# Second convolution of a graph stage as three filters: odd taps on a sum, tap differences on each half of the tokens

### Which function is being tuned?

```python
xc = jnp.transpose(x, (0, 2, 1))                       # x: (32, 256, 128)
h = jax.nn.relu(_bn(_conv1d(xc, conv1_w, 0), bn1_g, bn1_b, bn1_m, bn1_v))
h = _bn(_conv1d(h, conv2_w, 8), bn2_g, bn2_b, bn2_m, bn2_v)      # 17 taps, padding 8
x_conv = jnp.transpose(jax.nn.relu(h + xc), (0, 2, 1))
...
x_in = jnp.concatenate([x_conv, x_nmp], axis=-1)
gi = x_in @ w_ih.T + b_ih
```

### What does the change do?

There are again three filters with 9, 8 and 9 taps, in another form. With B the odd taps applied to the sum of the two halves (8 taps, p_both), odd tokens are B plus 9 differences of taps on the odd half (p_odd), and even tokens are B plus 9 differences on the even half (p_even). All three have 256 columns now. The order on TensorE is p_odd, distances, p_both, p_even. VectorE writes scale * B + x to both halves in one instruction of 512 columns and adds each of the other two with one instruction of 256; ScalarE's copy is gone. GpSimd prepares two sets of differences. The split weights are 8, 9 and 9 blocks of 128 columns (before: 17 and 9). In the first step VectorE's split of the first difference set stands ahead of the split of h1.

```diff

...
@@ -159,19 +159,18 @@
     EVEN, ODD = (TAPS + 1) // 2, TAPS // 2
     PAD = TAPS // 2
     M = N // 2
-    MS = M + EVEN - 1
-    MP = MS + 2
+    MS = M + ODD - 1
+    MP = MS + 3
     INNER = slice(PAD // 2, PAD // 2 + M)
-    ME = M + 2
     L0, R0, KD = (0, 64), (32, 96), 27
         ph = Phase(nc, ctx, "g_")
         sb, pair, sem = ph.sb, ph.pair, ph.sem
         conv1 = pair("conv1", [P, P])
-        conv2 = pair("conv2", [P, TAPS * P])
-        tap_sums = sb("tap_sums", [P, EVEN * P])
-        conv2s = pair("conv2s", [P, EVEN * P])
+        conv2 = pair("conv2", [P, ODD * P])
+        gaps_o, gaps_e = sb("gaps_o", [P, EVEN * P]), sb("gaps_e", [P, EVEN * P])
+        conv2o, conv2e = pair("conv2o", [P, EVEN * P]), pair("conv2e", [P, EVEN * P])
         w_lr = pair("w_lr", [P, G * P])
         w_msg = sb("w_msg", [P, P])
         w_ih = pair("w_ih", [P, 2 * 3 * P])
...
@@ -229,14 +226,14 @@
         hT = sb("hT", [P, S])
         p_conv2 = ph.psum("p_conv2", [P, S])
-        p_sum, p_Bo = (p_conv2[:, k * G * M:(k + 1) * G * M].rearrange("p (g m) -> p g m", g=G) for k in range(2))
+        p_odd, p_both = (p_conv2[:, k * G * M:(k + 1) * G * M].rearrange("p (g m) -> p g m", g=G) for k in range(2))
         p_msg = p_conv2
         p_nmp = ph.psum("p_nmp", [P, S])
         p_lr = p_nmp[:, 0:N]
         p_xT = ph.psum("p_xT", [P, S])
         p_conv1 = p_xT
         p_dist = ph.psum("p_dist", [P, G, 2, N])
-        p_Ae = p_dist[:, 1].rearrange("p a n -> p (a n)")[:, 0:G * ME].rearrange("p (g m) -> p g m", g=G)
+        p_even = p_dist[:, 1].rearrange("p a n -> p (a n)")[:, 0:G * M].rearrange("p (g m) -> p g m", g=G)
         p_back = p_dist[:, 0, :, :].rearrange("p a b -> p (a b)")
         p_r = ph.psum("p_r", [P, S])
         p_z = ph.psum("p_z", [P, S])
...
@@ -330,9 +327,11 @@
                 if isinstance(s.t, int) and s.t == 0:
                     pool.wait_ge(w_in[CONV2], 16)
                     taps = stages[CONV2][:].rearrange("p (k d) -> p k d", k=TAPS)
-                    sums = tap_sums[:].rearrange("p (k d) -> p k d", k=EVEN)
-                    pool.tensor_tensor(sums[:, 0:ODD], taps[:, 0:2 * ODD:2], taps[:, 1:2 * ODD:2], ALU.add).then_inc(sums_ready, 1)
-                    pool.tensor_copy(sums[:, ODD], taps[:, 2 * ODD]).then_inc(sums_ready, 1)
+                    for_odd, for_even = (t_[:].rearrange("p (k d) -> p k d", k=EVEN) for t_ in (gaps_o, gaps_e))
+                    pool.tensor_tensor(for_odd[:, 0:ODD], taps[:, 0:2 * ODD:2], taps[:, 1:2 * ODD:2], ALU.subtract).then_inc(gaps_ready, 1)
+                    pool.tensor_copy(for_odd[:, ODD], taps[:, 2 * ODD]).then_inc(gaps_ready, 1)
+                    pool.tensor_tensor(for_even[:, 1:EVEN], taps[:, 2:TAPS:2], taps[:, 1:2 * ODD:2], ALU.subtract).then_inc(gaps_ready, 1)
+                    pool.tensor_copy(for_even[:, 0], taps[:, 0]).then_inc(gaps_ready, 1)
                 if a.live():
                     need(pool, t1_ready, a.t + 1)
...
@@ -364,6 +363,10 @@
             def high_part(k):
                 act.wait_ge(w_in[k], 16)
+                if k == CONV2:
+                    odd_taps = stages[k][:].rearrange("p (k d) -> p k d", k=TAPS)[:, 1:2 * ODD:2]
+                    act.activation(conv2.hi[:].rearrange("p (k d) -> p k d", k=ODD), odd_taps, ACT.Copy).then_inc(w_hi, 1)
+                    return
                 act.activation(weights[k][0].hi[:], stages[k][:], ACT.Copy).then_inc(w_hi, 1)
             for k in range(FIRST):
...
@@ -373,9 +376,6 @@
             def body(s):
                 b = s.back(1)
                 if b.live():
-                    act.wait_ge(conv2_done, 2 * b.t + 1)
-                    need(act, conv_summed, 3 * b.t)
-                    act.activation(Bo[:], p_Bo, ACT.Copy).then_inc(Bo_ready, 1)
                     act.wait_ge(nmp_done, b.t + 1)
                     act.activation(nm.hi[:], p_nmp[:], ACT.Copy).then_inc(nmp_hi, 1)
                 if s.live():
...
@@ -408,8 +408,9 @@
                     for h in (h1f, h1.hi):
                         act.activation(h[:, :, :, INNER], p1, ACT.Relu, bias=scales[:, 2:3], scale=scales[:, 0:1]).then_inc(h1_hi_f, 1)
                     if isinstance(s.t, int) and s.t == 0:
-                        act.wait_ge(sums_ready, 2)
-                        act.activation(conv2s.hi[:], tap_sums[:], ACT.Copy).then_inc(w_hi, 1)
+                        for n, (dst, src) in enumerate(((conv2o, gaps_o), (conv2e, gaps_e))):
+                            act.wait_ge(gaps_ready, 2 * (n + 1))
+                            act.activation(dst.hi[:], src[:], ACT.Copy).then_inc(w_hi, 1)
                         act.wait_ge(q_ready, 1)
                         act.activation(q_hi[:], q[:], ACT.Copy).then_inc(q_hi_ready, 1)
                         act.wait_ge(hs_ready, 1)
...
@@ -490,17 +491,16 @@
                     dve.wait_ge(x_in[s.p], 16 * (s.u + 1))
                     layer_norm_stats(dve, X, s, stats, mv, stats_done, mv_done)
                 if b.live():
-                    dve.wait_ge(conv2_done, 2 * (b.t + 1))
-                    dve.wait_ge(Bo_ready, b.t + 1)
-                    dve.tensor_tensor(even[:], p_Ae[:, :, 0:M], Bo[:], ALU.add).then_inc(conv_summed, 1)
-                    dve.tensor_tensor(odd[:], p_Ae[:, :, 1:1 + M], Bo[:], ALU.add).then_inc(conv_summed, 1)
-                    dve.wait_ge(conv_summed, 3 * b.t + 2)
-                    dve.tensor_tensor(odd[:], p_sum, odd[:], ALU.subtract).then_inc(conv_summed, 1)
+                    dve.wait_ge(conv2_done, 2 * b.t + 1)
                     dve.wait_ge(x_hi_f, 2 * (b.t + 1))
                     v4, x4 = (r.rearrange("p (g m e) -> p e g m", g=G, e=2) for r in (v[:], xf[:, b.p]))
-                    for e, (y, count) in enumerate(((even, 1), (odd, 3))):
-                        dve.wait_ge(conv_summed, 3 * b.t + count)
-                        dve.scalar_tensor_tensor(out=v4[:, e], in0=y[:], scalar=scales[:, 1:2], in1=x4[:, e], op0=ALU.mult, op1=ALU.add).then_inc(v_ready, 1)
+                    both = p_both.rearrange("p g (a m) -> p a g m", a=1).broadcast_to([P, 2, G, M])
+                    dve.scalar_tensor_tensor(out=v4, in0=both, scalar=scales[:, 1:2], in1=x4, op0=ALU.mult, op1=ALU.add).then_inc(both_scaled, 1)
+                    dve.wait_ge(both_scaled, b.t + 1)
+                    for e, p_y in ((1, p_odd), (0, p_even)):
+                        if e == 0:
+                            dve.wait_ge(conv2_done, 2 * (b.t + 1))
+                        dve.scalar_tensor_tensor(out=v4[:, e], in0=p_y, scalar=scales[:, 1:2], in1=v4[:, e], op0=ALU.mult, op1=ALU.add).then_inc(v_ready, 1)
                     dve.wait_ge(nmp_hi, b.t + 1)
                     need(dve, n_done, b.t)
                     dve.tensor_tensor(nm.lo[:], p_nmp[:], nm.hi[:].bitcast(F32), ALU.subtract).then_inc(nmp_split, 1)
...
@@ -510,7 +510,11 @@
                     dve.tensor_tensor(xs.lo[:, a.p], p_xT[:], xs.hi[:, a.p].bitcast(F32), ALU.subtract).then_inc(x_split, 1)
                 if first:
                     dve.wait_ge(w_hi, FIRST + 1)
-                    dve.tensor_tensor(conv2.lo[:], stages[CONV2][:], conv2.hi[:].bitcast(F32), ALU.subtract).then_inc(w_split_rest, 1)
+                    odd_taps = stages[CONV2][:].rearrange("p (k d) -> p k d", k=TAPS)[:, 1:2 * ODD:2]
+                    conv_hi, conv_lo = (t_[:].rearrange("p (k d) -> p k d", k=ODD) for t_ in (conv2.hi, conv2.lo))
+                    dve.tensor_tensor(conv_lo, odd_taps, conv_hi.bitcast(F32), ALU.subtract).then_inc(w_split_rest, 1)
+                    dve.wait_ge(w_hi, FIRST + 2)
+                    dve.tensor_tensor(conv2o.lo[:], gaps_o[:], conv2o.hi[:].bitcast(F32), ALU.subtract).then_inc(w_split_rest, 1)
                     dve.wait_ge(h1_hi_f, 2)
                     dve.tensor_tensor(h1.lo[:, :, :, INNER], h1f[:, :, :, INNER], h1.hi[:, :, :, INNER].bitcast(F32), ALU.subtract).then_inc(h1_split, 1)
                 if b.live():
...
@@ -530,8 +534,8 @@
                     bb = b_msg[:].rearrange("p (a d) -> p a d", a=1).broadcast_to([P, T, P])
                     dve.tensor_tensor(mb[:], p_msg[:].rearrange("p (t d) -> p t d", t=T), bb, ALU.add).then_inc(msg_biased, 1)
                     if first:
-                        dve.wait_ge(w_hi, FIRST + 2)
-                        dve.tensor_tensor(conv2s.lo[:], tap_sums[:], conv2s.hi[:].bitcast(F32), ALU.subtract).then_inc(w_split_rest, 1)
+                        dve.wait_ge(w_hi, FIRST + 3)
+                        dve.tensor_tensor(conv2e.lo[:], gaps_e[:], conv2e.hi[:].bitcast(F32), ALU.subtract).then_inc(w_split_rest, 1)
                     else:
                         dve.wait_ge(h1_hi_f, 2 * (a.t + 1))
                         dve.tensor_tensor(h1.lo[:, :, :, INNER], h1f[:, :, :, INNER], h1.hi[:, :, :, INNER].bitcast(F32), ALU.subtract).then_inc(h1_split, 1)
...
@@ -548,7 +552,7 @@
                         dve.wait_ge(msg_hi_f, 2)
```

(30 more changed lines are left out.)

### What does the profiler show before the change?

One profiled execution on the slowest core, in us unless ns is written; L12 is line 12 of the kernel. 1 busy time (PEld: TensorE's weight loads), 2 busy tenths in 40 slices (PEclk: granted clock), 3 DMA queues, 4 the chain that ended last, 5 costly groups with the idle time before them and its releaser, 6 DMA issues. The chain is left out here.

```text
span 1095.1 us, 23331 instructions
## 1 busy us (share of the span) xinstructions
PE 970.5 (89%) x6792; PEld 855.9 (78%) x6792; DVE 769.1 (70%) x2044; ACT 671.3 (61%) x1451; POOL 503.7 (46%) x512
## 2 busy tenths in 40 slices
PE   4999999999999578999999959873399999799997
PEld 3988988998898335766766848762399999799997
DVE  5777877787776668999999758988265555355553
ACT  4566556546655469888898628871255555355553
POOL 5232223222321027877778544667244444244454
PEclk9999999999999799999999989975699999899999
DMA  5311221131110022233333039724345443333331
GB/s 182 98 49 49 67 77 48 48 96 48 48 38 1 25 82 78 78 78 78 78 78 65 14 98 313 224 96 139 93 134 146 123 125 108 87 95 97 96 96 49
DMA packets 82408, 99.15 MB, mean 91 GB/s; under 512 B 9243, under 2 KB 68258, under 8 KB 82186
## 3 DMA queue, kind: packets, MB, share of 16 engines
q1 hardware_dynamic: 72122, 74.24, 24.9%
q0 software_dynamic: 8752, 21.25, 5.6%
q10 hardware_dynamic: 1440, 2.50, 0.7%
HBM read 72.33 MB, written 27.02 MB: 91 GB/s over the span
## 5 line engine op out<-in xcount | busy, mean ns | idle before, releaser
L1855 PE MATMUL e_p_y<-w,e_gT 128*128 (+1 forms) x852 | 118.2, 275 | 0.0
L1800 DVE TENSOR_TENSOR e_g<-e_sl,e_p_h 128x342 f32<-128x342 f32 x142 | 72.6, 511 | 61.9 <-ACT e_sl L1766 53.2
L1752 POOL DMA_INDIRECT sorted_scratch<-e_xg x71 | 69.0, 972 | 91.2 <-DVE e_xg L1810 86.9
L1770 ACT ACTIVATE e_gT<-e_p_gx 128x384 f32<-128x384 f32 x142 | 69.6, 490 | 64.4 <-PE e_p_gx L1845 64.4
L1750 POOL DMA_INDIRECT out<-e_xg x71 | 68.9, 970 | 87.3 <-DVE e_xg L1810 79.9
L1766 ACT ACTIVATE e_sl<-e_p_h 128x342 f32<-128x342 f32 x142 | 64.9, 457 | 70.0 <-PE e_p_h L89 70.0
L1855 PEld LDWEIGHTS e_p_y<-w,e_gT 128*128 128x128 f32 (+1 forms) x852 | 106.1, 191 | 0.4 <-issue 0.4
L87 PE MATMUL e_p_h<-w_hi,e_xT_hi 128*128 x284 | 104.9, 369 | 1.5 <-DVE e_g L1800 0.8
L1804 DVE TENSOR_TENSOR e_xT_lo<-e_p_gx,e_xT_hi 128x128 fp32r<-128x128 f32 x142 | 41.4, 292 | 84.6 <-ACT e_xT_hi L1774 84.0
L1011 DVE SCALAR_TENSOR_TENSOR m_c<-m_p_x,m_vecs,m_c 128x506 f32<-128x506 f32 (+2 forms) x144 | 95.5, 735 | 3.8 <-ACT m_c L875 3.8
L88 PE MATMUL e_p_h<-w_lo,e_xT_hi 128*128 x284 | 92.6, 326 | 0.0
(11 more groups left out here) (387 smaller groups left out, 3277.6 us busy)
## 6 DMA issues: line engine op xcount, KB each, us to landing
e_xg<-sorted_scratch SPq DMA_DIRECT2D x142, 130.0 KB, 2.1
m_cum<-cum_scratch SPq DMA_DIRECT2D x16, 1024.0 KB, 7.8
g_adjT<-in_adjT SPq DMA_DIRECT2D x16, 512.0 KB, 3.9
g_adj<-in_adj SPq DMA_DIRECT2D x16, 512.0 KB, 5.0
c_adjT<-in_adjT SPq DMA_DIRECT2D x16, 512.0 KB, 6.7
x_tokens<-in_x SPq DMA_DIRECT2D x16, 256.0 KB, 5.0
sorted_scratch<-nothing SPq DMA_DIRECT2D x2, 1040.0 KB, 9.6
sorted_scratch<-nothing SPq DMA_DIRECT2D x12, 130.0 KB, 3.0
```

The costliest lines, as they stand in the source:

```text
L1752: sent = pool.indirect_dma_start(sorted_dram[1], home, xg[:, b], None, bounds_check=ROWS - 1, oob_is_err=False)
L1770: act.activation(gT[:, c % D3], p_gx[i % 2][:, 0:len(CH)], ACT.Copy).then_inc(q["gT_ready"], 1)
L1800: dve.tensor_tensor(g[:, i % D3], sl[:, i % 2], p_h3[i % 2][:, 0:HP], ALU.mult).then_inc(q["g_ready"], 1)
L1855: last = pe.matmul(p_y[d % 2][:, 0:P], gT[0:r, d % D3, k], w2k[:, bass.ts(e, P)], start=k == 0, stop=k == len(CH) - 1)
```

### How long did it take before?

| What | us |
|---|---|
| Median of 3 runs (lowest, highest) | 1097.49 (1097.17, 1101.68) |
| The profiled execution, its own time | 1096.82 |
| Its span in the profile | 1095.1 |
| TensorE matmul busy, from 100 to 200 us of the span (graph stage) | 99.41 |
| VectorE busy, same stretch | 76.99 |
| ScalarE busy, same stretch | 60.81 |
| TensorE's idle time ahead of its first long convolution | 1.49 |
| VectorE combining ops, mean of one: even, odd, odd minus, then two scale-and-add of 256 | 0.42, 0.41, 0.42, 0.48, 0.48 |
| VectorE scale-and-add of 512 columns, mean of one: costliest (L561), other ones (L472) | 1.08, 0.69 |

### What did the forecast say?

TensorE was taken to bound the graph stage; + 2.2 us late start - 0.8 us narrower matmuls = + 1.4 us, plus something for a slower clock, gave 1099.1 us, no measurable change; range 1097.0 to 1102.0 us.

### Did it help?

Change in run time: +0.50%.

The changed kernel takes 1103.52 us (median of 15 runs, 1102.37 to 1107.17), the kernel before 1098.66 us beside it (15 runs, 1096.76 to 1101.68). The ratio is 1.0050, with a 95% interval of 1.0039 to 1.0061: 4.9 us slower by the medians, where 1.4 us had been summed up and "no measurable change" said.

What follows compares the result with a forecast made beforehand.

Steps and rivals of the forecast that it cites:

- What bounds the stage: Graph stage: TensorE bounds it, busy 99.41 of 100 us; 78 matmuls per step stay, 27 narrower ones save 0.8 us.
- The work taken off VectorE and ScalarE: Combining in each step: two of five VectorE instructions and one ScalarE copy go, off the path; the rest becomes idle time.
- The feared instruction of 512 columns: VectorE's combining: at twice 1.08 us it would delay TensorE some 0.3 us in each of 16 steps, for 1105 us.
- The late start: First step: TensorE's first long convolution starts near 23.8 us instead of 21.61, 2.2 us later, and everything behind it shifts.
- what the longer pause does to TensorE's clock: First step, after some 3.7 us idle instead of 1.49: "something" added for a slower clock, on top of + 1.4 us.

### Why was the prediction wrong?

**The cause.** The changed kernel is 0.50% slower (1103.52 against 1098.66 us) because in the first step the split of a new set of weights stands ahead of the work that TensorE waits for. TensorE starts its first long convolution 2.14 us later, and stands idle for 4.0 instead of 1.5 us ahead of it; behind that longer pause its matmuls start every 0.21 instead of 0.12 us, in both traces. With the split moved into idle time the changed kernel took 1.0006 of the time of the kernel before (0.9993 to 1.0018); the kernel before with nothing but the late split took 1.0042 of its time (1.0027 to 1.0057). So the order of the splits, and not the new form of the filters, is what costs most.

**What bounds the stage: right.** TensorE sets the steps, and its 78 matmuls per step stayed 78. The prediction expected to save 0.8 us over 16 steps, as 27 of them fall from 260 to 256 columns. The traces show 297.96 and 297.95 us for 14 steps before, 297.24 and 297.26 us after: 0.7 us, or 0.05 us per step.

**The work taken off VectorE and ScalarE: right.** Two combining instructions and one copy less per step are worth nothing that can be seen, as VectorE waits at that place for ScalarE's copy of the messages. In the step at 140 us that wait grew from 0.34 to 0.62 us. The feared instruction of 512 columns with a doubled input and an output of stride two took 0.75 us, within the range of 0.69 to 1.08 that its neighbours had given.

**The late start: right in kind and size.** The prediction read 2.2 us off the order of the first step (ScalarE's high part until 21.0 us, then 1.34, 0.8 and 0.68 us on VectorE). From the message product, TensorE's work just ahead, to the first long convolution the traces show 3.40 us before and 5.54 after, twice each: 2.14 us.

**The step that failed: what the longer pause does to TensorE's clock.** The prediction mentioned a slower clock after some 3.7 us of idle time and gave it some 0.2 us: a sum of 1.4 us and a forecast of 1.6. This is the term that was mis-sized. In the first trace of the changed kernel the granted clock behind the pause is 0.50 (1.2 GHz) from 24 to 28 us, and the stretch from the first filter to the next step's transposes costs 14.00 us instead of 11.55: 2.45 us, more than the late start itself. The three terms, 2.14 + 2.45 - 0.72, give the 3.87 us by which the stage is longer in that pair of traces. The trace of the kernel before had shown the price: a matmul of 256 columns started every 0.21 us ahead of the pause and every 0.12 us later, so 27 of them at the slow rate cost 27 x 0.09 = 2.4 us more. That product was left undone. What the term is worth over many executions is told by the changed kernel with 20 matmuls of no use put into the pause, the late split kept: the clock was full at the filter's start and the kernel took 1.0016 of the kernel before (1.0001 to 1.0031), instead of 1.0050, which is 3.1 us by the medians and 3.7 us by the ratios.

The Trainium skill, page "TensorE: Matmul & The Clock Gate", Part 1, says that "the default state is throttled, and activity releases the throttle." The traces agree: full clock at the first filter where TensorE had worked through much of the pause, half behind the 4.0 us pause.

**A term that the sum left out: GpSimd's second set of differences.** GpSimd prepares two sets of weights in place of one, 2.34 us each, while VectorE normalises the first x. A VectorE instruction of 0.34 us that started beside such a piece took 2.36 us. Between the second traces of the two kernels TensorE's message product moved by that from 18.05 to 20.16 us, 2.11 us, where the prediction had nothing; between the first traces it did not move (18.21 us in both), as the weights had landed later in that execution of the changed kernel. No run takes this away by itself, so its share of the 4.9 us is not shown.

**What stays open.** The slow clock is not a fixed cost of the change. The kernel before, with its pause of 1.5 us, had none of it in one trace and 2.6 us of it (14.19 against 11.55 us) in another; the changed kernel had 2.5 and 1.5 us, the changed kernel with the split moved earlier 1.3 and 1.5 us.

Two different things lie behind these numbers. In both traces of the changed kernel, and in one with the earlier split, the granted clock fell from 1.00 to 0.50 in or just behind the pause (4.04, 3.63 and 2.30 us long). In the three other slow traces, with pauses of 1.49, 1.31 and 4.19 us, no fall is recorded: the 8 matmuls ahead of the pause were slow to their end (1.91 us, against 1.24 us at the fast rate), and the filter went on like that.

What the change adds on average is the difference of two averages, and two traces each don't give it: between the second traces of before and after, the clock even went the other way and the stage, counted from the message product to the last transposes, was only 0.22 us longer (315.54 against 315.76 us). That leaves the timed runs. Late start and shorter steps make + 1.4 us of their 4.9 (0.39 to 0.61% is 4.3 to 6.7 us); filling the pause gave 3 to 4 us back (the mean granted clock of the timed runs agrees: 0.944 in the median of the changed kernel, 0.947 with the pause filled and in the kernel before), and GpSimd's second piece can add up to 2.1 us in some executions. These parts come to more than the whole, so they cannot all be paid in full each time; how often each is paid is open. A small part may also arise later, in the Mamba block, whose time moved between 283.6 and 287.6 us over these traces.

The changed kernel with the split moved earlier was expected at 0.999 of the kernel before and came in at 1.0006, some 1.8 us more. GpSimd's second piece is the likeliest reason, but this too is argued and not shown; the 0.7 us that the steps save could not be seen in its whole time.

### What carries over to other kernels?

When new constants have to be prepared, their place in the order of the first step counts for more than what the loop saves: look for the idle time of each engine before the first use, and put the preparation there. Here it fitted into 1.5 us of ScalarE and 4.1 us of VectorE that stood idle a few instructions earlier. Look also at what the engine that makes the constants runs beside: GpSimd's second piece here held up VectorE's work for the very first step. A delay that leaves TensorE idle should be priced twice, as the delay and as the matmuls behind it at the slow rate that the trace shows elsewhere, here 0.21 instead of 0.12 us each; and how often that second price is paid should be looked for in more than one trace.

### What did the runs show of the hardware that was not expected?

- TensorE's clock at the same point of one and the same kernel differs between executions. After 1.49 us of pause the 24 matmuls of the first filter took 3.03 us in one trace and 5.39 in the other. The Trainium skill, page "TensorE: Matmul & The Clock Gate", Part 1, calls the window in which the chip looks at activity "free-running — it doesn't reset when your kernel starts"; two unlike traces of one kernel agree with that.
- The granted clock in the profile does not show every slow stretch. In the second trace of the kernel before, only 11 matmuls lie between 24 and 26 us and 12 between 26 and 28, where the first trace has 17 and 19, and the column says 1.00 for both. The distance between starts is the surer sign.
- A VectorE instruction of 0.34 us on 128 columns that started beside GpSimd's combination of 1024 columns of weights took 2.36 us, as long as GpSimd's 2.34. It took 0.34 us in the traces in which GpSimd started later.
- A VectorE scale-and-add of 512 columns that reads PSUM with one half repeated and writes with stride two took 0.75 us, against 0.69 us for one on plain operands.
